# The stretch between the last attention scores and the third expert: a new order of work on three engines

### What does this kernel compute?

```python
x = _layernorm(x + _attn(x, x, x, ..., True), ln1_g, ln1_b)
x = _layernorm(x + _attn(x, ctx, ctx, ..., False), ln2_g, ln2_b)
# _moe(x):
router_weights = softmax(xf @ rw + rb)
topw, topi = top_k(router_weights, 2); topw = softmax(topw)
h = gelu(einsum('td,edf->etf', xf, w1) + b1, approximate=False)   # 8 experts, 512 hidden
eo = einsum('etf,efd->etd', h, w2) + b2
out = einsum('etd,te->td', eo, combine)
x = _layernorm(x + out, ln3_g, ln3_b)
```

### What does the change do?

On TensorE, the last weighing inside the rounds comes ahead of the probabilities' transposes; the first two upward products are cut into halves of 256 tokens, the first halves ahead of the sixth pair's transposes, the second halves behind the last weighing; the last projection moves behind the upward products of the second expert; the last rows' transposes and the second chunk's logits move one step later. The first gates' transposes use the bank `act_ps` instead of `dve_ps`. On VectorE, the router's first part comes ahead of the last mixing, its gates ahead of the eighth remainder, the last residual behind it. On ScalarE, two copies to `yT` come later and the gates' function earlier.

```diff
@@ -609,22 +609,23 @@
 
             gelu(0)
             gelu(1)
+            gelu(2)
             yT_copy(UNITS + 1)
-            gelu(2)
             gelu(3)
             leading(3)
             gelu(4)
             gelu(5)
+            router_exp(0, 1)
             gelu(6)
             gelu(7)
             leading(7)
-            yT_copy(UNITS + 3)
-            router_exp(0, 1)
 
             for g in range(2, STEPS):
                 for n in range(g * FC, (g + 1) * FC):
                     gelu(n)
                 leading((g + 1) * FC - 1)
+                if g == GATES0_STEP + 1:
+                    yT_copy(UNITS + 3)
                 if g == EXP2_STEP:
                     router_exp(1, 1)
 
@@ -790,6 +791,8 @@
                     if t >= UNITS:
                         pe.wait_ge(logits_used, 1)
                         pe.wait_ge(yT_ready, p)
+                    if p == PAIRS - 1:
+                        pe.wait_ge(gate_rows_ready, 1)
                     for l in range(2):
                         mm = nc.tensor.transpose(act_ps[:, l * P:(l + 1) * P], xn[:, l, :], ident[:])
                     mm.then_inc(xnT_ready, 1)
@@ -915,38 +918,42 @@
                 side_stage(t)
                 if t == 0:
                     offset(0, probsT_ps[:, 1, 0:D])
-                if t == UNITS - 1:
-                    probs_transpose(t)
                 weigh(t)
                 for u in ROUTED.get(t, ()):
                     if u < 10:
                         logits(u)
                 if t > 0:
                     queries(t)
-                if t < UNITS - 1:
-                    probs_transpose(t)
+                probs_transpose(t)
                 project(t)
                 if t == OFFSET_ROUND:
                     await_side(pe, OPEN_V)
                     offset(1, dve_ps[:, 0:D])
-                xn_transpose(t)
-
-            def up(n):
+                if t < UNITS - 1:
+                    xn_transpose(t)
+
+            def up_part(n, first, w):
 
                 c, e, k = n // FC // E, n // FC % E, n % FC
                 pe.wait_ge(w1_lo_ready, e + 1)
-                pe.wait_ge(y2T_lo_ready, (c + 1) * TPC)
-                if n == 0:
+                pe.wait_ge(y2T_lo_ready, c * TPC + (first + w) // P)
+                if n < 2:
                     pe.wait_ge(shifted, UNITS - 1)
-                elif n == 2:
+                elif n < FC:
                     pe.wait_ge(shifted, UNITS)
-                elif n >= FC:
+                else:
                     pe.wait_ge(gelu_ready, n - FC + 1)
-                f = slice(k * P, (k + 1) * P)
-                tok = slice(c * CH, (c + 1) * CH)
-                nc.tensor.matmul(up_bank(n), w1_hi[:, e, f], y2T_hi[:, tok], start=True, stop=False)
-                nc.tensor.matmul(up_bank(n), w1_hi[:, e, f], y2T_lo[:, tok], start=False, stop=False)
-                nc.tensor.matmul(up_bank(n), w1_lo[:, e, f], y2T_hi[:, tok], start=False, stop=True).then_inc(up_ready, 1)
+                f, t = slice(k * P, (k + 1) * P), slice(first, first + w)
+                tok = slice(c * CH + first, c * CH + first + w)
+                nc.tensor.matmul(up_bank(n)[:, t], w1_hi[:, e, f], y2T_hi[:, tok], start=True, stop=False)
+                nc.tensor.matmul(up_bank(n)[:, t], w1_hi[:, e, f], y2T_lo[:, tok], start=False, stop=False)
+                mm = nc.tensor.matmul(up_bank(n)[:, t], w1_lo[:, e, f], y2T_hi[:, tok], start=False, stop=True)
+                if first + w == CH:
+                    mm.then_inc(up_ready, 1)
+
+            def up(n):
+
+                up_part(n, 0, CH)
 
             def down(j):
 
@@ -954,7 +961,7 @@
                 e, t = g % E, slice(first, first + w)
                 pe.wait_ge(w2_lo_ready, e + 1)
                 if j == 2:
-                    pe.wait_ge(gate_rows_ready, 1)
+                    pe.wait_ge(summed_ready, PAIRS)
                 elif j > 2:
                     pe.wait_ge(term_ready, j - 2)
                 for k in range(FC):
@@ -980,43 +987,42 @@
             def gate_transpose(c):
 
                 pe.wait_ge(gate_ready, c + 1)
-                if c == 0:
-                    pe.wait_ge(summed_ready, PAIRS)
-                    bank = dve_ps
-                else:
-                    pe.wait_ge(yT_ready, PAIRS)
-                    pe.wait_ge(logits_used, CHUNKS)
-                    bank = act_ps
+                pe.wait_ge(yT_ready, PAIRS - 1 + c)
+                pe.wait_ge(logits_used, c + 1)
                 for j in range(TPC):
-                    mm = nc.tensor.transpose(bank[0:E, j * P:(j + 1) * P], gate[:, c * TPC + j, :], ident[:])
+                    mm = nc.tensor.transpose(act_ps[0:E, j * P:(j + 1) * P], gate[:, c * TPC + j, :], ident[:])
                 mm.then_inc(gateT_ready, 1)
 
 
+            up_part(0, 0, HALF)
+            up_part(1, 0, HALF)
+            xn_transpose(UNITS - 1)
             probs_transpose(UNITS)
             project(UNITS)
             logits(10)
             logits(11)
             weigh(UNITS + 1)
-            up(0)
-            up(1)
+            up_part(0, HALF, HALF)
+            up_part(1, HALF, HALF)
             up(2)
             up(3)
             xn_transpose(UNITS + 1)
-            project(UNITS + 2)
             up(4)
             up(5)
             up(6)
             up(7)
+            project(UNITS + 2)
             down(0)
-            xn_transpose(UNITS + 3)
             for g in range(2, STEPS + 1):
                 if g < STEPS:
                     for n in range(g * FC, (g + 1) * FC):
                         up(n)
                 if g == GATES0_STEP:
                     gate_transpose(0)
+                if g == GATES0_STEP + 1:
+                    xn_transpose(UNITS + 3)
                 down(g - 1)
-                if g == GATES0_STEP:
+                if g == GATES0_STEP + 1:
                     for u in range(TILES + TPC, UNITS):
                         logits(u)
                 if g == ROWS_STEP:
@@ -1203,7 +1209,7 @@
             def rows_copy(c):
 
                 dve.wait_ge(gateT_ready, c + 1)
-                nc.vector.tensor_copy(gate_rows[:, c, :], (dve_ps, act_ps)[c][0:E, :]).then_inc(gate_rows_ready, 1)
+                nc.vector.tensor_copy(gate_rows[:, c, :], act_ps[0:E, :]).then_inc(gate_rows_ready, 1)
 
             def remainder(n):
 
@@ -1293,19 +1299,19 @@
 
             residual(UNITS)
             router_logits(0)
+            router_first(0)
             mix(UNITS + 1)
             remainder(0)
             remainder(1)
-            residual(UNITS + 2)
             remainder(2)
             remainder(3)
-            router_first(0)
             remainder(4)
             router_second(0)
             remainder(5)
             remainder(6)
+            router_gates(0)
             remainder(7)
-            router_gates(0)
+            residual(UNITS + 2)
 
             for g in range(2, STEPS):
                 for n in range(g * FC, (g + 1) * FC):
@@ -1314,11 +1320,10 @@
                         rows_copy(0)
                     if g in (GATES0_STEP + 1, GATES0_STEP + 2) and n % FC == 1:
                         add_expert(2 * g - 6)
-                if g == GATES0_STEP:
+                if g == GATES0_STEP + 1:
+                    add_expert(1)
                     router_logits(1)
-                elif g == GATES0_STEP + 1:
-                    add_expert(1)
-                else:
+                elif g > GATES0_STEP:
                     add_expert(g - 1)
                 if g == EXP1_STEP:
                     router_first(1)
```

### What does the profiler show before the change?

The page is one execution under the profiler, slowest core; times in us unless marked ns, Lnnn a source line. Parts: engine busy times, 40 slices in busy tenths (PEclk is TensorE's granted clock), DMA queues, the critical chain, the costliest instruction groups (busy, mean ns, idle before and its releaser), DMA issues.

```text
span 187.2 us, 4743 instructions
## 1 busy us (share of the span) xinstructions
PE 167.3 (89%) x1760; PEld 124.5 (67%) x1760; DVE 154.3 (82%) x288; ACT 130.0 (69%) x237; POOL 92.0 (49%) x128
## 2 busy tenths in 40 slices
PE   7998998999989986999659999999999999999810
PEld 3655675565547654886548888888888888888800
DVE  4886999889998996469996799999869998666890
ACT  3648677597959775579842898887897888898000
POOL 6499967896986843687799992000001100000020
PEclk9999999999999999699969999999999999999975
DMA  4476341514222100021026900000192010000001
GB/s 113 103 194 172 79 134 26 131 30 134 69 58 82 37 0 4 0 84 32 0 79 177 306 8 0 0 0 0 57 295 104 2 46 10 4 0 0 2 0 56
DMA packets 16310, 12.29 MB, mean 66 GB/s; under 512 B 2920, under 2 KB 12944, under 8 KB 16288
## 3 DMA queue, kind: packets, MB, share of 16 engines
q1 hardware_dynamic: 14672, 11.28, 21.1%
q10 hardware_dynamic: 1616, 0.72, 1.4%
HBM read 10.91 MB, written 0.56 MB: 61 GB/s over the span
## 4 chain that ended last, share of the span: by engine, by line
PE 62%; DVE 15%; POOL 8%; ACT 6%; issue 5%; DVEq 0%; ACTq 0%; POOLq 0%
PE probsT_ps L964 15%; PE scores_ps L947 7%; PE scores_ps L948 7%; PE scores_ps L949 7%; PE dve_ps L964 6%; PE probsT_ps L884 3%; PE scores_ps L764 3%; DVE h_lo L1212 3%; POOL xn L1470 3%; POOL w_lo L1482 2%; DVE probs L1118 2%; ACT probs L532 2%; POOL vals L1397 2%; PE dve_ps L847 1%; DVE top L1097 1%
## 5 line engine op out<-in xcount | busy, mean ns | idle before, releaser
L605 ACT ACTIVATE probs<-scores_ps,bias_cols 128x512 f32<-128x512 f32 x64 | 44.3, 694 | 19.1 <-PE scores_ps L949 18.6
L1212 DVE TENSOR_TENSOR h_lo<-probs,h_hi 128x512 fp32r<-128x512 f32 x64 | 44.6, 733 | 10.3 <-ACT h_hi L597 10.1
L597 ACT CAST h_hi<-probs 128x512 fp32r<-128x512 f32 x64 | 38.0, 622 | 0.0
L1513 POOL TENSOR_TENSOR rstd<-ve,neg_half 128x2 f32<-128x2 f32 (+1 forms) x3 | 2.8, 923 | 65.6 <-DVE ve L1251 65.6
L947 PE MATMUL scores_ps<-y2T_hi,w_hi 128*128 128x512 f32 x64 | 25.7, 402 | 0.0
L948 PE MATMUL scores_ps<-y2T_lo,w_hi 128*128 128x512 f32 x64 | 25.1, 392 | 0.0
L949 PE MATMUL scores_ps<-y2T_hi,w_lo 128*128 128x512 f32 x64 | 25.0, 391 | 0.0
L1097 DVE TENSOR_REDUCE top<-scores_ps 128x16 f32<-128x1024 f32 (+1 forms) x16 | 17.3, 1084 | 2.9 <-PE scores_ps L724 1.6
L964 PE MATMUL probsT_ps<-h_hi,w_hi 128*128 128x512 f32 (+1 forms) x48 | 18.9, 394 | 0.5 <-DVE h_lo L1212 0.5
L964 PE MATMUL probsT_ps<-h_lo,w_hi 128*128 128x512 f32 (+1 forms) x48 | 18.2, 379 | 0.0
L964 PE MATMUL probsT_ps<-h_hi,w_lo 128*128 128x512 f32 (+1 forms) x48 | 18.2, 378 | 0.0
(11 more groups left out here) (177 smaller groups left out, 349.7 us busy)
## 6 DMA issues: line engine op xcount, KB each, us to landing
vals<-gates_dram SPq DMA_DIRECT2D x16, 256.0 KB, 5.2
raw_sb<-in_L_xattn_e_w SPq DMA_DIRECT2D x8, 256.0 KB, 3.6
x_sb<-in_L_xattn_e_w SPq DMA_DIRECT2D x8, 256.0 KB, 2.8
res<-in_x SPq DMA_DIRECT2D x8, 64.0 KB
ctx_sb<-in_ctx ACTq DMA_DIRECT2D x2, 256.0 KB, 5.9
spread<-keysT SPq DMA_DIRECT2D x32, 16.0 KB
out<-x_sb SPq DMA_DIRECT2D x8, 64.0 KB
x_sb<-in_x SPq DMA_DIRECT2D x1, 256.0 KB, 3.0
```

The lines of the kernel that those rows point to most:

```text
L597: nc.scalar.copy(h_hi[:, n % (2 * FC), :], h_raw[:, n % 4, :]).then_inc(h_hi_ready, 1)
L605: nc.scalar.activation(h_raw[:, n % 4, :], up_bank(n), ACT.Gelu, bias=bias_cols[:, i:i + 1]).then_inc(gelu_ready, 1)
L1212: nc.vector.tensor_tensor(h_lo[:, slot, :], h_raw[:, n % 4, :], h_hi[:, slot, :].bitcast(F32), ALU.subtract).then_inc(h_lo_ready, 1)
```

### How fast was the old version?

| | |
|---|---|
| median of the runs | 189.19 us |
| the profiled execution's own time | 188.88 us |
| its span | 187.2 us |
| TensorE matmul busy | 167.3 us, 89% of the span |
| VectorE, ScalarE, GpSimd busy | 82%, 69%, 49% |
| TensorE's share of the chain that ended last | 62% |
| one GELU (L605), one cast (L597) on ScalarE | 694 ns, 622 ns |
| one remainder of the cast (L1212) on VectorE | 733 ns |

### Did it help?

Run time went up by 2.7%.

The changed kernel takes 192.57 us (median of 4 runs, 192.36 to 192.88) against 189.12 us (4 runs, 188.27 to 190.2): slower by about 3.4 us between these medians. The kernel before runs in a faster and a slower state (186.1 to 190.51 us over all its runs on record), so the ratios given from here on, and the medians in the table of the experiments, are those of fast runs. The ratio here is 1.0274, 95% interval 1.0222 to 1.0326, by which the loss is nearer 5 us.

The account below looks back on a forecast made before the run. TensorE, always busy from 101 us, was taken as the bound, so the time follows step 4's first product: -5.3 + 5.8 + 1.2 + 0.8 = +2.5 us, taken as +2.1, giving 191.3 us, range 189.2 to 193.8.

Parts of the forecast that it names:

- The direction: Whole kernel: slower by over 1% given 0.56, within 1% 0.37, faster by over 1% 0.07.
- a new wait: TensorE before the third downward product: waits for GELU, casts, copy, split and GpSimd's remainder, some 5.8 us.
- The loss by the clock: TensorE after idling at the new wait: slow clock costs 1.2 us before step 4.
- The logits: Second chunk's logits, moved behind the new wait on TensorE: add 0.8 us before step 4.
- the sum of 2.5: Start of step 4: -5.3 + 5.8 + 1.2 + 0.8 = +2.5 us.
- doubt about the clock: Some doubt about the clock loss, for which the +2.5 us at step 4 was taken as +2.1.
- The gain of the early part: TensorE before the third downward product: last upward product of step 3 ends near 98.5, not about 104; 5.3 us gained.
- The step that failed: TensorE busy 69.00 of 69.00 us from 101 us: the time moves as much as step 4's first product.
- The rival in the prediction: Early part gains 8 us rather than 5.3, clock stays up: about 187.4 us; no chance of its own stated.

### Why the prediction had the sign and not the size

The main cause of the slowdown is the order of GpSimd's list, which the change did not touch. The third w2 remainder (the small part of the third expert's second weights, without which that expert's downward product can't start) stands there behind the split of the last two tiles, and the change moved these tiles, the last rows, behind the upward products of step 3. TensorE idles 4.2 us for that remainder. The same lateness holds up the fourth remainder, the last w2 load that waits for it, and the gates' DMA behind that load in SyncE's queue, so VectorE waits 12.1 us. With the third remainder and the fourth cast and remainder moved into GpSimd's idle gap, and nothing else, the kernel took 187.37 us where the changed one took 192.30 on the same chip.

The prediction was 191.3 us, 2.1 us above before; measured are 192.57, about 3.4 us above between the medians and 2.7% by the ratio. The direction and the first wait were foreseen; the second loss, behind step 4, was not.

- That a new wait arises between the last upward product of step 3 and the third downward product, for GpSimd's remainder: right. It was put at 5.8 us; the time between the two grew by 6.1 us, of which 4.2 are the wait itself and 1.3 one for the last rows' norm, which had been taken as ready.
- The loss by the clock was put at 1.2 us: the product ran from 102.22 to 106.85 us, 4.63 instead of 2.75, so 1.9. The granted clock was 0.50, that is 1.2 GHz, from 100 to 104 us, after TensorE had stood idle from the last rows' transposes at 97.55 on. The logits were put at 0.8 and took 0.8. To go from the sum of 2.5 down to 2.1 for doubt about the clock was thus the wrong way.
- The gain of the early part was put at 5.3 us: it was 7.75. With the weighing ahead of the transposes and the halves in place, the granted clock was 1.00 from 72 to 80 us, where it had been 0.82 and 0.76, and the first gates came at 90.06 instead of 95.60; no run tells these moves apart. With the last rows alone put back to their old place the kernel took 185.81 us, below the 187.88 of the kernel before on that chip, so the early part as a whole does gain.
- The step that failed is the first one: that the time moves by as much as the first product of step 4 does, since TensorE was busy in 69.00 of 69.00 us behind it. That product moved by 1.07 us, less than the 2.5 of the sum, and the kernel by 3.4: what is lost behind it, some 2.5 us, stood in the sum at nothing. A stretch in which one engine never waits shows that the others are ahead in this run, not by how much. The gates had landed, by an estimate, some 3.5 us ahead of their use, and the change took that away: their store was issued at 104.50 instead of 97.91. The lag grew to 2.3 us at step 5 and 3.7 at step 8, where TensorE now waits 1.0 us for the second chunk's gates, which VectorE makes. In the trace with the gates' store ahead of the last two loads the lag does not grow (1.6 us at step 4, 1.7 at step 8).
- That the forecast came as near as 1.3 us is partly luck: the gain that was put 2.45 us too low and the loss of some 2.5 us behind step 4 that was left out nearly cancel.
- Of the two waits, TensorE's for the remainder and VectorE's for the gates, neither alone is the price. With the third remainder ahead of the split alone the kernel took 190.77 us, with the gates' store ahead of the last two loads alone 191.87, with both 187.53, and the kernel before on that chip 187.88.
- The rival in the prediction, a gain of 8 us with the clock up and 187.4 us as the end, had the right gain: 7.75 us came. The clock did not stay up.

What stays open: how much of the 2.5 us behind step 4 is the gates' DMA alone. TensorE's wait for the second chunk's gates is part of it, and stands also where VectorE hardly waits for the first ones: 0.6 us with both edits, 1.0 with the remainders in the gap, none with the gates first alone. The change also moved the second chunk's logits one step later, and no run put them back. With the gates first the profiled execution loses nothing behind step 4, but the median of that kernel is only 0.4 us below the changed one, timed on another chip. Nor does any run give back, with the last rows in their new place, more than the loss: the best of them, 187.37 and 187.53 us, are level with the kernel before.

### What carries over to other kernels?

When work moves later on one engine, follow what its result feeds through the lists of the engines that were not edited: whatever stands behind it there moves too, here a weight remainder that has nothing to do with the rows, a load that waits for the remainder's buffer, and a store that only shares the load's queue. A long stretch at full busy is no proof that the start of the stretch alone sets the end; read also by how much each other engine's inputs come ahead of their use. And where two waits stand in a row, removing one tells less than it seems: remove both, or their common cause.

### What was not expected of the hardware?

GpSimd's power on 128x2 elements took 2.81 us in the changed kernel and 1.01 before. In both it ended 0.6 us after a run of VectorE's remainders had ended: before, 86.62 + 1.01 = 87.63 against 85.79 + 1.26 = 87.05; after, 92.48 + 2.81 = 95.29 against 92.83 + 1.87 = 94.70. The rows of before and of after, from the timelines:

```profile
85.79 1.26 DVE L1212 TENSOR_TENSOR h_lo<-probs,h_hi 128x512 fp32r<-128x512 f32 x2
...
86.62 1.01 POOL L1465 TENSOR_TENSOR rstd<-veps,neg_half 128x2 f32<-128x2 f32 x1
```

```profile
92.48 2.81 POOL L1470 TENSOR_TENSOR rstd<-veps,neg_half 128x2 f32<-128x2 f32 x1
...
92.83 1.87 DVE L1218 TENSOR_TENSOR h_lo<-probs,h_hi 128x512 fp32r<-128x512 f32 x3
```

With the last rows back in their old place the power took 1.01 us too, from 84.47 to 85.48, beside three remainders; the second of them ended at 84.90 and the third began at 84.95, and the power ended 0.58 us after that short pause. In the changed kernel the three remainders follow one another without a pause.

It goes the other way round too. With the third and fourth w2 remainder moved into GpSimd's gap, an operation of VectorE's router on 128x4 elements ended at 86.55 + 1.08 = 87.63, when GpSimd's remainder beside it had ended at 87.61; in the changed kernel, with GpSimd idle there, it took 0.16 us. The rows of the changed kernel and of that variant:

```profile
85.93 0.16 DVE L1194 TENSOR_TENSOR r_one<-r_one 128x4 f32<-128x4 f32 x1
```

```profile
86.55 1.08 DVE L1194 TENSOR_TENSOR r_one<-r_one 128x4 f32<-128x4 f32 x1
```

So in these traces a tiny operation of either engine lasted until a long one of the other had ended, and the last rows came 1.8 us later for it than with a power of 1.01 us. The Trainium skill says in "SBUF — State Buffer", section "Who interferes with whom", that a VectorE instruction with two inputs in SBUF contends with a GpSimd instruction that reads SBUF. These ends agree with that. For VectorE's operation the two kernels differ only in where GpSimd's remainders stand, so it is shown that they held it up; no run here took VectorE's remainders away from beside the power, so for the power it is not shown.
